# SSD inputs of a Mamba-2 layer: B and C kept by state in rows of their own, chunks stored in pairs

## What was changed

B and C by state move from `xt_s` to a tensor `bc_s`, one row of 4096 bytes for each state and block of 1024 tokens, stored with one DMA in place of two cut by chunks. A step's load shrinks from 896 to 640 columns; B and C come in four block buffers `bcl`, loaded for two groups at a time. Chunks are put in pairs into four buffers of two and stored two at a time. The loads of steps 0 and 1 are issued at `SSD0 - 6` in place of `SSD0 - 2`, with waits on what they need alone; the waits for all stores move to `SSD0` and to ScalarE's first `front`. `carry_in` waits for the step's `cb` matmul in place of the step's load; `decayed` and `back` take over the wait on that load.

```diff
-    xt_s = nc.dram_tensor("xt_s", [G, NCH, 128, 896], BF16, kind="Internal").ap()
+    xt_s = nc.dram_tensor("xt_s", [G, NCH, 128, 640], BF16, kind="Internal").ap()
+    bc_s = nc.dram_tensor("bc_s", [G, 2, 128, 2048], BF16, kind="Internal").ap()
...
-    stage = [V(57344 + i * 1280, 640, BF16) for i in range(4)]
+    stage2 = [V(o, 1280, BF16) for o in (57344, 59904, 88064, 90624)]
+    stage = [stage2[(n // 2) % 4][:, (n % 2) * 640:(n % 2) * 640 + 640] for n in range(8)]
...
-    sin = [V(66624 + i * 1792, 896, BF16) for i in range(4)]
+    sin = [V(66624 + i * 1792, 640, BF16) for i in range(4)]
+    bcl = [V(32768 + i * 4096, 2048, BF16) for i in range(4)]
...
+    def by_state(i):
+        g, c = step(i)
+        b, t = bcl[2 * (c // 8) + g % 2], (c % 8) * CK
+        return b[:, t:t + CK], b[:, 1024 + t:1024 + t + CK]
...
 # SyncE
+        def bc_load(p, hf):
+            if p >= 1:
+                e.wait_ge(S["cb"], 32 * (p - 1) + 16 * (hf + 1))
+                e.wait_ge(S["ce"], 30 * (p - 1) + 14 + 16 * hf)
+            for g in range(2):
+                e.dma_start(out=bcl[2 * hf + g][:, :], in_=bc_s[2 * p + g, hf]
+                            ).then_inc(S[f"bcl_ld{hf}"], 16)
...
         def step_load(i):
             g, c = step(i)
+            if i % 32 == 20 and i + 32 < NSTEP:
+                bc_load(i // 32 + 1, 0)
+            if i % 32 == 4 and i >= 32:
+                bc_load(i // 32, 1)
...
             for n in pre_items(d - 2):
                 g, c = n // 16, n % 16
-                e.wait_ge(S["stg"], n + 1)
-                e.dma_start(out=xt_s[g, c][:, 0:640], in_=stage[n % 4][:, :]
-                            ).then_inc(S[f"stg_st{n % 4}"], 16)
+                if n % 2 == 1:
+                    e.wait_ge(S["stg"], n + 1)
+                    p = n // 2
+                    e.dma_start(out=xt_s[g, c - 1:c + 1].transpose([1, 0, 2]),
+                                in_=stage2[p % 4][:, :].rearrange("p (c t) -> p c t", c=2)
+                                ).then_inc(S[f"stg_st{p % 4}"], 16)
             for kb in pre_ended(d):
                 e.wait_ge(S["bcact"], kb + 1)
-                for j in range(2):
-                    e.dma_start(
-                        out=xt_s[kb // 2, (kb % 2) * 8:(kb % 2) * 8 + 8, :,
-                                 640 + j * 128:768 + j * 128].transpose([1, 0, 2]),
-                        in_=bcb[kb % 2][:, j * 1024:(j + 1) * 1024].rearrange(
-                            "p (c t) -> p c t", t=128)).then_inc(S[f"bc_st{kb % 2}"], 16)
+                e.dma_start(out=bc_s[kb // 2, kb % 2], in_=bcb[kb % 2][:, :]
+                            ).then_inc(S[f"bc_st{kb % 2}"], 16)
...
-            if d == SSD0 - 2:
...
+            if d == SSD0 - 6:
+                e.wait_ge(S["stg_st0"], 16 * 3)
+                e.wait_ge(S["bc_st0"], 16 * 2)
...
+                e.wait_ge(S["pt"], 120)
+                e.wait_ge(S["bc"], 15)
+                bc_load(0, 0)
+                step_load(0)
+                step_load(1)
...
+            if d == SSD0:
...
+                bc_load(0, 1)
...
 # TensorE, front
-            sl = sin[i % 4]
-            e.wait_ge(S[f"sin_ld{i % 4}"], 16 * (i // 4 + 1))
+            if i % 16 == 0:
+                e.wait_ge(S[f"bcl_ld{(i // 16) % 2}"], 32 * (i // 32 + 1))
...
 # ScalarE, token_major
-            if n >= 4:
-                e.wait_ge(S[f"stg_st{n % 4}"], 16 * (n // 4))
-            e.activation(stage[n % 4][:, :], psT[n % 3][:, 0:640], AF.Silu,
+            p = n // 2
+            if p >= 4 and n % 2 == 0:
+                e.wait_ge(S[f"stg_st{p % 4}"], 16 * (p // 4))
+            e.activation(stage[n % 8], psT[n % 3][:, 0:640], AF.Silu,
...
 # VectorE, carry_in
-            e.wait_ge(S[f"sin_ld{i % 4}"], 16 * (i // 4 + 1))
+            e.wait_ge(S["cb"], i + 1)
```

More of the change, by code:

```diff
@@ L425, in sync_program @@
                 e.dma_start(out=cdx[:, :], in_=cd_s.rearrange("h c -> (h c)").unsqueeze(0)
                             .broadcast_to([128, H * NCH])).then_inc(S["cdx_ld"], 16)
-                step_load(0)
-                step_load(1)
+            if d == SSD0:
+                for j in range(4):
+                    e.wait_ge(S[f"stg_st{j}"], 16 * 16)
+                for j in range(2):
+                    e.wait_ge(S[f"bc_st{j}"], 16 * 8)
+                e.wait_ge(S["pt"], 128)
+                e.wait_ge(S["bc"], 16)
+                bc_load(0, 1)
@@ L760, in front @@
                 e.wait_ge(S["cbs"], i)
-            e.matmul(pb[2][:, 0:128], sl[:, 640:768], sl[:, 768:896],
-                     start=True, stop=True).then_inc(S["cb"], 1)
+            bs, cs = by_state(i)
+            e.matmul(pb[2][:, 0:128], bs, cs, start=True, stop=True).then_inc(S["cb"], 1)
             e.wait_ge(S[f"lhs_ld{i % 4}"], 16 * (i // 4 + 1))
@@ L774, in back @@
             sl = sin[i % 4]
+            e.wait_ge(S[f"sin_ld{i % 4}"], 16 * (i // 4 + 1))
             e.wait_ge(S["mcb"], i + 1)
@@ L1030, in front @@
         def front(i):
+            if i == 0:
+                for j in range(4):
+                    e.wait_ge(S[f"stg_st{j}"], 16 * 16)
+                for j in range(2):
+                    e.wait_ge(S[f"bc_st{j}"], 16 * 8)
             e.wait_ge(S["diff"], i + 1)
@@ L1322, in state_major @@
             if k >= 2:
-                e.wait_ge(S[f"bc_st{k % 2}"], 32 * (k // 2))
+                e.wait_ge(S[f"bc_st{k % 2}"], 16 * (k // 2))
             t = slice((k % 2) * 1024, (k % 2) * 1024 + 1024)
@@ L1339, in carry_in @@
             e.tensor_tensor(heads(ce[n % 2]), heads(eb[n % 2]),
-                            sin[i % 4][:, 768:896].unsqueeze(1).broadcast_to([128, 8, 128]),
+                            by_state(i)[1].unsqueeze(1).broadcast_to([128, 8, 128]),
                             OP.mult).then_inc(S["ce"], 1)
```

## What the kernel has to compute

```python
xn = _layernorm(x)
x = x + mamba2(xn) + ffn(xn)
# mamba2
proj = rmsnorm(xn) @ in_proj_w.T              # X (4096), A_dt (64), B (1024), C (1024), gate (4096)
conv_out = silu(rmsnorm(conv1d(X, B, C)))     # depthwise, 4 taps
dt = softplus(A_dt @ dt_w.T + dt_b); A = -exp(A_log) * dt
Y_diag  = einsum(Lmat * (C @ B.T), X)         # in a chunk; Lmat is the masked exp of sums of A
states  = einsum(B, decay_from, X)            # one state for each chunk, then a scan over chunks
Y_carry = (C @ h_prev) * exp(A_cs)
out = x + (rmsnorm(Y + Y_carry) * silu(gate)) @ out_proj_w.T
# ffn
ffn = gelu(clip(round(xn @ W1.T / 0.1)) * 0.1) @ W2.T
```

## Baseline

| what | value |
|---|---|
| time, median of 3 runs | 3760.67 us (3756.63 to 4138.69) |
| profiled execution: time, span | 3759.67 us, 3758.1 us (core 5, the slowest) |
| spans of the cores | 3726.1 to 3758.1 us |
| busy: TensorE, VectorE, ScalarE | 97%, 49%, 38% |
| chain that ended last | TensorE 85%, DMA 7% (`xt_s<-arena` 3%) |
| DMA packets | 274773, of these 65777 under 512 B |
| chunk store `xt_s<-arena`, 160 KB, x128 | 5.8 us to landing (median) |
| B, C store `xt_s<-arena`, 256 KB, x32 | 4.4 us to landing (median) |

### One profiled run, no edit

One profiled execution on the slowest core, in us unless ns is written; L12 is line 12 of the kernel. 1 busy time (PEld: TensorE's weight loads), 2 busy tenths in 40 slices (PEclk: granted clock), 3 DMA queues, 4 the chain that ended last, 5 costly groups with the idle time before them and its releaser, 6 DMA issues.

```text
span 3758.1 us, 53656 instructions; the slowest of 8 cores (3726.1 to 3758.1 us)
## 1 busy us (share of the span) xinstructions
PE 3662.4 (97%) x19026; PEld 1694.4 (45%) x19026; DVE 1836.2 (49%) x2492; ACT 1420.8 (38%) x1631; POOL 126.8 (3%) x251
## 2 busy tenths in 40 slices
PE   7999999998999999999999999999999999999999
PEld 3444444444444444444444444444444444444444
DVE  6677777763223566766666676233421334211212
ACT  5434334355545776676776775101100111000000
POOL 0000000000200000000000000000000000000000
PEclk8899999999999999999999999999999999999999
DMA  7333323247887555555655555888888888794541
GB/s 215 62 68 73 74 68 79 65 100 185 227 234 194 135 141 130 133 139 127 138 136 126 140 131 130 247 194 198 188 166 246 188 192 204 169 276 101 119 116 68
DMA packets 274773, 556.34 MB, mean 148 GB/s; under 512 B 65777, under 2 KB 131473, under 8 KB 266577
## 3 DMA queue, kind: packets, MB, share of 16 engines
q1 hardware_dynamic: 218402, 346.13, 31.7%
q0 software_dynamic: 28080, 156.26, 25.1%
q10 hardware_dynamic: 28032, 50.53, 4.5%
HBM read 535.23 MB, written 172.78 MB: 188 GB/s over the span
## 4 chain that ended last, share of the span: by engine, by line
PE 85%; DMA 7%; SPq 3%; DVE 2%; issue 2%; ACT 1%; DVEq 0%; ACTq 0%; POOLq 0%
PE pb L708 46%; PE pb L831 14%; PE ps L831 8%; PE pb L863 7%; DMA xt_s<-arena 3%; PE ps L863 2%; DMA arena<-w2t 2%; PE ps L768 1%; PE pb L781 1%; PE pb L800 1%; DMA arena<-x_n 1%; SPq L516 1%; PE pb L792 1%; PE ps L691 1%; PE pb L691 1%
## 5 line engine op out<-in xcount | busy, mean ns | idle before, releaser
L708 PE MATMUL pb<-arena 128*128 128x512 bf16 x9280 | 2081.4, 383 | 2.7 <-DVE arena L1235 2.6
L708 PEld LDWEIGHTS pb<-arena 128*128 128x128 bf16 x9280 | 911.2, 99 | 1087.0 <-issue 94.2
L831 PE MATMUL pb<-arena 128*128 128x512 bf16 x2688 | 582.8, 379 | 3.2 <-DMA arena<-w2t 3.2
L831 PEld LDWEIGHTS pb<-arena 128*128 128x128 bf16 x2688 | 262.9, 98 | 321.1 <-issue 4.7
L863 PE MATMUL pb<-arena 128*128 128x512 bf16 x1472 | 355.9, 380 | 2.9 <-DVE arena L1455 2.9
L1127 ACT ACTIVATE norm_slab<-arena 128x1024 bf16<-128x1024 bf16 x64 | 67.7, 1058 | 739.4 <-DMA yg_s<-arena 306.6
L1235 DVE TENSOR_SCALAR arena<-pb 128x512 f32<-128x512 f32 x256 | 176.2, 688 | 299.0 <-PE pb L708 288.5
L831 PE MATMUL ps<-arena 128*128 128x512 bf16 x1408 | 308.1, 380 | 10.8 <-DMA arena<-w2t 9.2
L1429 DVE TENSOR_TENSOR arena<-arena,norm_slab 128x1024 f32<-128x1024 f32 x64 | 78.3, 1224 | 366.1 <-ACT norm_slab L1127 365.7
L1231 DVE TENSOR_TENSOR arena<-pb,arena 128x512 f32<-128x512 f32 x128 | 88.2, 690 | 333.6 <-PE pb L708 333.6
L981 ACT ACTIVATE arena<-arena 128x512 bf16<-128x512 f32 x256 | 161.3, 631 | 214.6 <-DVE arena L1241 190.8
(11 more groups left out here) (142 smaller groups left out, 2741.7 us busy)
## 6 DMA issues: line engine op xcount, KB each, us to landing
arena<-w2t POOLq DMA_DIRECT2D x30, 2048.0 KB, 18.3
arena<-w_in POOLq DMA_DIRECT2D x80, 512.0 KB, 6.5
arena<-w1t POOLq DMA_DIRECT2D x64, 512.0 KB, 5.7
a_s<-arena SPq DMA_DIRECT2D x64, 512.0 KB, 4.8
arena<-es_s SPq DMA_DIRECT2D x120, 256.0 KB, 4.3
arena<-xt_s SPq DMA_DIRECT2D x128, 224.0 KB, 5.0
craw_s<-arena SPq DMA_DIRECT2D x48, 512.0 KB, 4.0
xt_s<-arena SPq DMA_DIRECT2D x128, 160.0 KB, 5.8
```

The source lines that it names most:

```text
L708: mm = e.matmul(bank[0:w, :], wsl[m % NW][:, k * w:(k + 1) * w], q4(xn[k], tb), start=(k == 0), stop=(k == NK - 1))
L831: mm = e.matmul(pb[2 * (u % 3) + tb], w2slab[u % 2][:, k * 128:(k + 1) * 128], q4(tile64[k], tb), start=(k == 0), stop=(k == 63))
```

## Timing with the edit

New time over old: 0.9925, so faster.

| what | before | after |
|---|---|---|
| time of the executions compared | 3755.38 to 3760.67 us | 3717.35 and 3736.45 us |
| ratio after / before | | 0.9925, 95% interval 0.9902 to 0.9948 |
| profiled execution: span of the slowest core | 3758.1 us (core 5) | 3715.8 us (core 5) |
| spans of all cores | 3726.1 to 3758.1 us | 3686.2 to 3715.8 us |
| stage of the transposes, first to last, on the eight cores | 315.9 to 326.6 us | 285.1 to 292.2 us |

In some executions of either kernel the cores of one die run at a lower clock; these are left out of the comparison, and of a profile with such a die the other die is read. The kernel became 0.75% faster: 3760.7 x 0.0075 = 28 us, by the interval 20 to 37 us.

What follows compares the result with a forecast made beforehand. It took the kernel as bound by TensorE (97% busy), stalling among the transposes. About 25 us of transposes, 2.5 of first load and 6 of clock made some 33, counted as 30: 3760.7 - 30 = 3731 us, range 3715 to 3751.

Steps and rivals of the forecast that it cites:

- took off 3 for other cores: Whole kernel: the slowest core may change and others may stall less, so some 33 us were counted as 30 us.
- a store that stood 11.5 us in the chain of waits: Stage of the transposes: a chunk store can sit 11.5 us behind bulky loads and the B, C stores.
- 25 of the 28.7 us of transposes waiting for ScalarE would go: Chunk transposes, about 860 to 1205 us: TensorE stands still 14.9 + 13.8 us; about 25 of 28.7 us should go.
- The few microseconds that it kept for bursts: Stage of the transposes: bursts of block loads and stores can outlast the deeper ring, leaving a few microseconds of stall.
- 6 of 8 us of slow clock would come back: Two 80 us windows at granted clock 0.94 hold about 8 us of slow running; 6 us counted as gain.
- Loading the first steps early would remove 2.5 us: First step's load, which adds 2.5 us of TensorE standing still: loading the first steps earlier removes it.
- The new wait in `carry_in` would cost nothing: Scan: carry_in waits for the front's product, nearly always done when VectorE arrives; TensorE's masked-product waits are 8.1 us in all.
- The way to a slower kernel: Scan: carry_in's new wait delays the masked product 0.6 us in 128 steps, 77 us, ending at 3808 us.
- eight slots, half as many stores and long B and C rows together: Stage of the transposes: these three together should remove most of the wait for chunk stores, about 25 of 28.7 us.

## Looking back

### Why the prediction was right

The prediction said 3731 us, 30 us less, in a range of 3715 to 3751 us. Measured were 0.75%, 28 us, with an interval of 20 to 37 us. **The main cause is the number of chunk slots.** With eight slots in place of four and nothing else of the change, the kernel took 0.9915 of the time before (0.9896 to 0.9934), against 0.9925 (0.9902 to 0.9948) for the whole change, and ScalarE's wait for chunk stores fell from 89.6 to 97.9 us on the eight cores to 10 to 24 us.

That 28 comes so near to 30 is partly luck: the two executions of the changed kernel that were compared, 3717 and 3736 us, lie 19 us apart. The firmer evidence is in the stretches that the change touches. By the medians of the eight cores they became 34 us shorter, where the prediction added up some 33 us before it took off 3 for other cores.

The mechanism by numbers: 128 chunks in the 290 us that the stage takes nearly without stalls are one chunk each 2.3 us. Four slots cover 9 us, eight cover 18. The prediction counted with a store that stood 11.5 us in the chain of waits. That is only part of the time for which a slot is held. Lines of the kernel before around the longest stall of core 5 (start, us, then engine and source line; SPq is SyncE's queue, 411 a B, C store, 342 and 344 the load of a block, 406 a chunk store, 1023 ScalarE's Silu of a chunk):

```profile
876.39 0.80 ACT L1023 ACTIVATE arena<-ps,arena 128x640 bf16<-128x640 bf16 x1
...
876.47 4.85 SPq L411 DMA_DIRECT2D xt_s<-arena  x2
881.47 5.03 SPq L342 DMA_DIRECT2D arena<-craw_s  x1
886.54 3.23 SPq L344 DMA_DIRECT2D arena<-craw_s  x1
...
890.38 16.41 SPq L406 DMA_DIRECT2D xt_s<-arena  x7
...
900.87 0.80 ACT L1023 ACTIVATE arena<-pb,arena 128x640 bf16<-128x640 bf16 x1 [13.05 <-DMA xt_s<-arena]
```

The chunk of 876.39 us waited 14 us for its store to be issued, because SyncE's list has the two B, C stores and the next block's loads ahead of it. Then it took 10.5 us until ScalarE could fill the same slot again, four chunks later. The slot was held for 24.5 us. Four slots therefore ran full again and again, and TensorE, three transposed chunks ahead at most, stood still with ScalarE. At the same place with eight slots alone SyncE spent 10.7 us on these four issues, and ScalarE waited 5.9 us in place of 13.1. The issues alone are not the cause: with B and C in rows of their own but four slots, where one B, C store took 1.1 us to issue at that place and the block's loads 0.8 and 1.7 us, ScalarE's wait was still 85 us in all.

The prediction's terms, one by one:

- *25 of the 28.7 us of transposes waiting for ScalarE would go.* 28.7 us became 3.9 on the same core: 24.8 us. The few microseconds that it kept for bursts are in the main the one stall of 3.3 us that is left.
- *6 of 8 us of slow clock would come back.* The windows of the whole stage on that core, before and after (us; busy us and instructions of TensorE, its weight loads, VectorE, ScalarE and GpSimd; granted clock, DMA share, GB/s), show it:

```profile
857.80:1181.90 324.10, 295.19 (x1794) 150.77 (x1793) 94.88 (x116) 165.28 (x218) 33.66 (x64) 0.96 0.82 217
```

```profile
841.50:1132.00 290.50, 286.56 (x1794) 148.97 (x1793) 95.36 (x116) 165.41 (x218) 35.67 (x65) 0.99 0.93 246
```

The same 1794 matmuls kept TensorE busy for 295.2 us before and for 286.6 us after, at a mean granted clock of 0.96 and 0.99. So 8.6 of the 33.6 us came back as clock, the other 25 as time that TensorE no longer stood still. The mechanism held and the size was somewhat low; it was worked out from two windows of the stage only, and from their mean clock, which also counts time in which TensorE stood still. By the medians of all cores the stage shortened by 320.4 - 289.6 = 30.8 us, with stalls of 26.4 us before and about 3 after, which leaves 7 to 8 us.
- *Loading the first steps early would remove 2.5 us.* Over the eight cores the way from the last transpose to the first decay matmul of the scan fell from 17.6 to 20.4 us to 17.3 to 17.4. The size is right, the credit only in part: with eight slots alone and the loads at the old place it was already 17.3 to 19.0 us. With B and C in rows of their own, four slots and the loads at the old place it was 19.3 to 24.9 us. From this the early place mostly makes up for the block loads that the change brings, but no run moved the loads alone.
- *The new wait in `carry_in` would cost nothing.* TensorE's waits for the masked product went from 8.1 to 6.3 us, and the scan from 1120.5 to 1119.4 us. The way to a slower kernel, 0.6 us more in each of 128 steps and an end at 3808 us, did not show.

What the prediction did not separate: it gave the gain to eight slots, half as many stores and long B and C rows together. Only the first carries it. The change with chunks stored one at a time from its eight slots took 0.9907 of the time before, as little as with pairs. The long rows alone, with four slots, brought 0.24% (0.11 to 0.37%) with 85 us of ScalarE's wait still there, and nothing that can be measured on top of the eight slots.

The short packets did cost DMA time. Between 845 and 1130 us on core 5, SyncE's queue took 72.1% of the DMA engines' time with them (eight slots and nothing else of the change) and 66.9% without (the change with chunks stored one at a time), at 245 and 246 GB/s; the other large queue took 20.1 and 22.2%, so about 3 of the 5 points remain over both. With eight slots this cost no time that can be measured: the two kernels took 0.9915 and 0.9907 of the time before. The Trainium skill, page "DMA: Bandwidth & Descriptors", section "Why small descriptors are slow (HBM only)", gives a 256-byte descriptor 11 cycles where its data take 8; the two traces agree that shorter packets cost more engine time for the same rate, but show only these shares, not the cycles.

### What to carry to other kernels

When an engine waits for stores to free its buffers, find out how long a buffer is held, from its filling to the landing of its store, and count in what the queue issues ahead of that store. Divide by the time between two fills. Here the longest stall gives 24.5 / 2.3, ten to eleven buffers, as an estimate for that one place; the landing of 11.5 us alone gives five, and the median landing of 5.8 us fewer than three. Four left TensorE standing still for 28.7 us on one core, eight for 3.6 us (with the slots alone changed); no number between or above was run. More buffers alone can be worth the whole gain even where each store then lands later; try them alone before rearranging the data. When loads are merged into larger blocks, look at what waits behind the first block, and issue that block earlier.

### What the runs showed of the hardware that was not expected

Chunk stores of 160 KB landed later in the faster kernels: on core 5 after 5.8 us by the median before, 9.0 us with eight slots alone, 8.8 us with the change and chunks stored one at a time. The DMA engines were busy for 0.75 and 0.85 of two 80 us windows before, for 0.99 and 1.00 after the whole change. A shorter stage moves the same bytes in less time, and up to eight chunk stores in place of four can be on their way at once; the runs do not tell these two apart.

One long stall costs more than its length. Windows of the kernel before around the stall of 10.5 us on core 5 (us, then busy us of TensorE and the other engines, granted clock, DMA share, GB/s):

```profile
891.00:902.00 11.00, 0.54 (x5) 0.22 (x4) 1.82 (x2) 0.80 (x1) 0.60 (x1) 0.75 0.91 257
902.00:908.00 6.00, 4.96 (x22) 2.27 (x21) 0.00 (x0) 5.39 (x7) 0.00 (x0) 0.60 0.28 95
908.00:915.00 7.00, 7.00 (x49) 3.80 (x48) 2.46 (x3) 2.93 (x5) 0.00 (x0) 1.00 0.96 234
```

TensorE was busy for 0.5 of 11 us, and the granted clock fell within them. In the 6 us behind, with work at hand, the mean granted clock was 0.60, mostly the lower of the two levels (1.2 GHz of 2.4): an estimated 0.4 x 6 = 2.4 us of work lost. Then it was full again.

The start of the kernel differs from core to core, and there the clock stood at neither of these two levels. Two windows of core 5 in the kernel before:

```profile
60.00:70.00 10.00, 10.00 (x50) 4.75 (x48) 5.28 (x12) 3.27 (x6) 0.00 (x0) 0.81 0.99 328
...
190.00:200.00 10.00, 10.00 (x40) 4.16 (x39) 3.94 (x5) 5.79 (x3) 0.53 (x1) 0.81 0.46 71
```

In every window of 10 us from 60 to 200 us the granted clock was 0.81, while TensorE was busy throughout; a projection matmul took 436 ns on average between 100 and 200 us, against 379 ns between 300 and 400 us at full clock. Core 4 had the same 0.81 between 100 and 200 us; the other six had 0.97 to 1.00, and so did core 5 in the changed kernel (0.97). With eight slots alone it was cores 6 and 7 that had 0.81 there; they came to the first transpose at 865 to 866 us, the other six at 837 to 839. Nothing of the change acts there, and the runs do not show what sets this level.
